# Second attention of a four-part transformer block: order of units in the plan, and PSUM banks of turns

## The chip, the cores and the metric

The kernel runs on one core of one Trainium2 chip. The metric is the device time of one execution in microseconds (us), lower is better. The kernel before has a median of 1533.3 us over 3 runs. The engines are called TensorE (PE in the rows; PEld is its loading of weights), VectorE (DVE), ScalarE (ACT), GpSimd (POOL) and SyncE (SP), each with an instruction queue of its own that it works through in order.

## What is computed

Everything is fp32. The input x is 4 sequences of 512 tokens by 512 values, and the context is 4 by 64 rows of 128 values. Four blocks follow one another, each on a normalised copy and each added to x:

```python
x = x + L0_xattn(_layernorm(x), ctx)   # 16 heads, softmax over the 64 context rows
x = x + L0_ffn(_layernorm(x))          # 512 -> 2048, relu squared, -> 512, one more dense 512x512, layernorm
x = x + L1_xattn(_layernorm(x), ctx)
x = x + L1_ffn(_layernorm(x))

# L1_xattn(q, latent_kv): 16 heads of 32
qp = q @ Wq.T
k, v = split(latent_kv @ Wkv_expand.T)
scores = where(causal, qh @ kh.T / sqrt(32), min)     # 512 x 64 for each head
out = softmax(scores) @ vh                            # back to 512 x 512
return out @ Wout.T

# L1_ffn(x): 64 experts, 4 for each token
top_vals, top_idx = top_k(xf @ w_router.T, 4)
w_tok = softmax(top_vals)
# each expert: its first 64 (token, weight) pairs, in the order of the tokens
g = silu(x_ec @ w_gate); u = x_ec @ w_up; y = (g * u) @ w_down     # 512 -> 384 -> 512
combined = scatter_add(y * w_ec) + (silu(xf @ w_sh_gate) * (xf @ w_sh_up)) @ w_sh_down
```

## The kernel before

**A plan that every engine walks.** `main_plan` (L366) writes out by hand one list of units, such as `("s", b, r)` or `("y", b, st)`. Each engine's program is a loop over this same list with a branch for each kind of unit, so the order of the list is the order of every engine's queue. Semaphores do the rest: an instruction that waits holds up everything that stands behind it on its own engine. No planner and no due times are involved.

**Halves and turns.** Every fp32 product is made of halves: a value is split into a high part, which ScalarE copies out of PSUM, and a low part, which VectorE makes as value minus high part. `three_pass` (L114) multiplies high by high, high by low and low by high. A "turn" is a unit in which TensorE writes a PSUM bank (a transpose through the identity, or a product such as the queries), ScalarE copies the high part (`t_hi` counts) and VectorE subtracts to the low part (`t_dve` counts), which also frees the bank. `own_bank` (L1082) makes TensorE wait until the bank of the turn is free. The two banks of the tile `tb` alternate (`bank`, L760), so a turn waits for the turn before the last; `FREED` names, for each turn, the semaphore that says its bank has been read. Units that are turns, in the second attention: `x` (the normalised x turned, one of its four columns), `q` (queries), `p` (probabilities turned), `vv` (values of the context), `o` (attention output), `rx` (the routed, normalised x turned), `rl` (router logits), `rc` (running counts) and `rt` (tables of tokens and weights). Besides `tb` there are four banks of the tile `acc`, used by the projection `y`, by the feed forward's sum before it and by the shared expert behind it, and two banks `sc` for scores.

**Steps.** The second attention runs in steps t = -2 to 35, eight to a sequence: M = 8, two groups of heads by four tiles of 128 tokens; r is t modulo 8 and b its quotient. `step(t)` (L407) lists the attention's units. In a step stand, in this order: the scores `s` of the item two steps on, the table's second half `tab`, two outputs `o` where r is 0 or 4, the turned probabilities `p`, `soft` (exponential on ScalarE, sum and reciprocal on VectorE, the multiplication that normalises on GpSimd) for the item whose scores stand at the head, `r_scale`, turns of x for the next sequence (r = 0, 1, 1, 2), the residual `res` of the projection of the step before, the queries `q` of the next sequence (r = 3, 4, 6, 7), and the projection `y` of the former sequence's token tile r (r = 0 to 3). VectorE's own first piece of work in `s` is the centring of the scores (it takes the row maximum from them). `ending(g)` (L468) lists the tail of the feed forward ahead, and `routing(g)` (L475) the routing of the former sequence, by lag behind its projection: `rx` 2, `rl` 3, `r_exp`, `rc` and `r_w` 4, `rt` 5; `tab` comes 6 behind, in `step`. A step of the plan is `step(g) + ending(g) + routing(g)`.

**Routing.** `rl` makes the logits of two token tiles; in the same unit VectorE chooses the four best (`choose`, L1680) and GpSimd makes the masks, the running "seen" and the payload of token numbers. `rc` multiplies the masks by a triangle of ones (`cumulate`, L1244) and VectorE ranks (`rank`, L1715). `r_w` weighs (`weigh`, L1706) and finds slots (`slot_columns`, L1724), from which GpSimd makes the payload of weights (L1054). `rt` sums the payloads into tables (`table_of`, L1257), which `tab` copies out (`tabulate`, L1733).

**Projection.** `project` (L1209) writes four groups of three-pass matmuls into `acc[:, st, :]`, one bank for each of the four token tiles, and waits for the residual of the sequence before in the same bank (L1214), long past by then. The residual (L1874) adds the bank to x on VectorE and frees it.

Behind step 35 stands the expert part: six units of the shared expert are spread over the plan's tail, then 64 experts with gathered tokens, gate, up and down products, up to the scatter and the last sums.

## Time and profile before

| what | value |
|---|---|
| median of 3 runs | 1533.3 us |
| lowest and highest | 1531.48 and 1534.61 us |
| the profiled execution, its time | 1530.52 us |
| its span | 1528.7 us |
| TensorE busy | 1417.0 us, 93% of the span |
| VectorE busy | 678.5 us, 44% |
| ScalarE busy | 395.9 us, 26% |
| GpSimd busy | 406.1 us, 27% |
| mean granted clock of TensorE | 0.966 |

The time of an execution is a little longer than the span of its profile, which runs from the first recorded instruction to the last. Busy shares are means over the whole span, and the span holds stages with different limits. The second attention's scores of step 0 start at 803.26 us and the last sequence's second group of outputs (`o`) starts at 1038.49 us. The granted clock is the share of TensorE's full clock that the chip's throttle granted.

### The profile page before, as it was taken

The numbers are of one execution on the slowest core, as the hardware profiler recorded it, in microseconds if no ns is written. First come the engines' busy times: TensorE is split into PE (matmuls) and PEld (weight loads), VectorE is DVE, ScalarE is ACT, GpSimd is POOL, SyncE is SP. The second block draws the span as 40 slices with busy tenths as digits, with TensorE's granted clock in tenths as the row PEclk, the third lists the DMA queues.
The fourth block names the chain that finished last, engine by engine and source line by source line (L and its number), as shares of the span: only waits on it lengthen the run. The fifth ranks groups of instructions, "written<-read, shape, count | busy, mean of one in ns | idle before, by whom it ended". The sixth has DMA issues, their size and how long they took to land.

```text
span 1528.7 us, 18149 instructions
## 1 busy us (share of the span) xinstructions
PE 1417.0 (93%) x6912; PEld 1008.3 (66%) x6912; DVE 678.5 (44%) x1279; ACT 395.9 (26%) x703; POOL 406.1 (27%) x459
## 2 busy tenths in 40 slices
PE   6989999999999999999995888787999999999997
PEld 5668888888888888887773677676444444444444
DVE  3456776765435225225339777673311111111127
ACT  3323333334322212213323343331211111111110
POOL 1001111112215216216324343342222222222215
PEclk9999999998999999989998999998999999999999
DMA  8942222434221001001112231347399999999998
GB/s 253 354 138 66 84 79 79 129 111 121 73 82 55 1 28 56 1 28 42 56 49 98 101 111 56 131 148 290 132 362 397 396 392 397 398 397 398 397 396 312
DMA packets 113205, 274.90 MB, mean 180 GB/s; under 512 B 19552, under 2 KB 36960, under 8 KB 113120
## 3 DMA queue, kind: packets, MB, share of 16 engines
q1 hardware_dynamic: 92784, 232.05, 41.1%
q10 hardware_dynamic: 13456, 25.43, 4.4%
q0 software_dynamic: 6880, 16.26, 4.2%
q8 instruction: 56, 0.92, 0.2%
q14 instruction: 29, 0.24, 0.0%
HBM read 232.02 MB, written 41.68 MB: 179 GB/s over the span
## 4 chain that ended last, share of the span: by engine, by line
PE 75%; DVE 11%; issue 4%; ACT 2%; POOL 1%; DMA 1%; DVEq 0%; ACTq 0%; POOLq 0%
PE sc L1309 10%; PE tb L116 7%; PE tb L118 7%; PE tb L117 7%; PE acc L116 6%; PE acc L118 6%; PE acc L117 6%; PE acc L1333 5%; PE acc L1287 5%; PE sc L118 3%; PE sc L117 3%; PE sc L116 3%; PE acc L1283 2%; PE tb L1091 1%; DVE e_ht L1916 1%
## 5 line engine op out<-in xcount | busy, mean ns | idle before, releaser
L964 POOL TENSOR_TENSOR f_h_lo<-f_h,f_h_hi 128x512 fp32r<-128x512 f32 x64 | 82.7, 1292 | 310.1 <-ACT f_h_hi L1555 310.1
L1913 DVE TENSOR_TENSOR e_h<-e_sg,sc 128x384 f32<-128x384 f32 x32 | 17.7, 554 | 236.3 <-PE sc L1309 236.3
L1827 DVE TENSOR_TENSOR f_h<-f_relu 128x512 f32<-128x512 f32 x64 | 53.8, 841 | 140.9 <-ACT f_relu L1551 135.7
L116 PE MATMUL tb<-f_xt_hi,up_hi 128*128 128x512 f32 x256 | 104.9, 410 | 2.2 <-DVE a_kbd L1856 2.2
L118 PE MATMUL tb<-f_xt_lo,up_hi 128*128 128x512 f32 x256 | 103.4, 404 | 0.0
L117 PE MATMUL tb<-f_xt_hi,up_lo 128*128 128x512 f32 x256 | 103.2, 403 | 0.0
L116 PE MATMUL acc<-dn_hi,f_h_hi 128*128 128x512 f32 x256 | 100.0, 391 | 0.5 <-POOL f_h_lo L964 0.5
L111 POOL TENSOR_TENSOR e_carriers<-ident 1x1 f32<-1x1 f32 x62 | 23.3, 376 | 288.7 <-ACT e_y L1636 284.7
L118 PE MATMUL acc<-dn_lo,f_h_hi 128*128 128x512 f32 x256 | 99.7, 389 | 0.0
L117 PE MATMUL acc<-dn_hi,f_h_lo 128*128 128x512 f32 x256 | 99.6, 389 | 0.0
L1333 PE MATMUL acc<-e_wd,e_ht 128*64 128x512 f32 x384 | 89.4, 600 | 8.1 <-DVE e_ht L1916 8.1
L1309 PE MATMUL sc<-e_wg,e_xgt 128*64 128x384 f32 x512 | 88.3, 487 | 3.8 <-DMA e_wu<-in_L_ffn_w_up 2.9
L1555 ACT CAST f_h_hi<-f_h 128x512 fp32r<-128x512 f32 x64 | 39.8, 621 | 188.1 <-PE acc L118 133.1
L1309 PE MATMUL sc<-e_wu,e_xgt 128*64 128x384 f32 x512 | 88.1, 486 | 0.0
L996 POOL TENSOR_TENSOR z_probs<-z_probs,z_rc 128x512 f32<-128x512 f32 x32 | 34.4, 1076 | 179.9 <-DVE z_rc L1781 179.9
L1309 PEld LDWEIGHTS sc<-e_wg,e_xgt 128*64 128x64 f32 x512 | 37.2, 137 | 56.5 <-issue 52.2
L1551 ACT ACTIVATE f_relu<-tb 128x512 f32<-128x512 f32 x64 | 38.2, 597 | 130.2 <-PE tb L118 130.1
L1309 PEld LDWEIGHTS sc<-e_wu,e_xgt 128*64 128x64 f32 x512 | 37.7, 137 | 44.8 <-issue 40.7
L1636 ACT ACTIVATE e_y<-acc,e_sweight 128x512 f32<-128x512 f32 x30 | 20.6, 687 | 155.2 <-PE acc L1333 155.2
L1025 POOL TENSOR_TENSOR a_probs<-a_probs,a_rc 128x512 f32<-128x512 f32 x32 | 33.4, 1045 | 102.9 <-DVE a_rc L1678 102.9
L116 PEld LDWEIGHTS tb<-f_xt_hi,up_hi 128*128 128x128 f32 x256 | 50.7, 198 | 13.5 <-DVE a_kbd L1856 3.0
L1333 PEld LDWEIGHTS acc<-e_wd,e_ht 128*64 128x64 f32 x384 | 24.7, 136 | 50.8 <-issue 36.6
(277 smaller groups left out, 3362.0 us busy)
## 6 DMA issues: line engine op xcount, KB each, us to landing
e_wd<-in_L_ffn_w_down SPq DMA_DIRECT2D x64, 768.0 KB, 18.9
e_wg<-in_L_ffn_w_gate SPq DMA_DIRECT2D x64, 768.0 KB, 17.9
e_wu<-in_L_ffn_w_up SPq DMA_DIRECT2D x64, 768.0 KB, 20.3
v_d<-f_v ACTq DMA_DIRECT2D x16, 512.0 KB, 4.7
z_v_raw<-v_d SPq DMA_DIRECT2D x64, 128.0 KB, 2.7
o_part<-sums_d SPq DMA_DIRECT2D x16, 512.0 KB, 9.8
sums_d<-zero_row ACTq DMA_DIRECT2D x1, 4352.0 KB, 16.4
f_wq<-in_L_xattn_Wq SPq DMA_DIRECT2D x16, 256.0 KB, 4.7
```

What stands on the lines that cost most here:

```text
L116: pe.matmul(out, l_hi, r_hi, start=first, stop=False)
L117: pe.matmul(out, l_lo, r_hi, start=False, stop=False)
L118: return pe.matmul(out, l_hi, r_lo, start=False, stop=last)
L964: pool.tensor_tensor(h_lo[:, c % 2, :], h_f[:, :], h_hi[:, c % 2, :].bitcast(F32), ALU.subtract)\
L996: pool.tensor_tensor(pr, pr, rc0[:, n % 2, :].unsqueeze(2).to_broadcast([P, HH, L]), ALU.mult)\
L1025: pool.tensor_tensor(pr, pr, rc[:, n % 2, :].unsqueeze(2).to_broadcast([P, GH, L]), ALU.mult)\
L1287: mm = pe.matmul(out, ws[:, k, i * P:(i + 1) * P], rxt[b][:, k, :], start=(k == 0), stop=(k == KT - 1))
L1309: mm = pe.matmul(out[c, 0:EI], xgt[:, q % 2, k, c], weights[(2 * q + j) % NSLOT][:, k, :], start=(k == 0), stop=(k == KT - 1))
L1333: mm = pe.matmul(yb[c, :], ht[:, t, c], wd[(2 * q + j) % NSLOT][:, t, :], start=(t == 0), stop=(t == IT - 1))
L1551: act.activation(relu[:, :], bank(u), ACT.Relu).then_inc(t_act, 1)
L1555: act.copy(h_hi[:, c % 2, :], h_f[:, :]).then_inc(h_hi_done, 1)
L1827: dve.tensor_tensor(h_f[:, :], relu[:, :], relu[:, :], ALU.mult).then_inc(h_done, 1)
```

## The change

No operation of arithmetic is added or left out; units change their places in the plan, and PSUM banks are dealt out in another way.

- The projection `y` of r = 1 to 3 stands directly behind the scores, ahead of the turned probabilities `p`; that of r = 0 directly behind `p`. Before, it was the last unit of TensorE in the step but for the routing.
- The projection uses two of the four banks of `acc` in turn (`st % 2`), so it waits for the residual of the projection two before it.
- Turns have four banks in place of two, from the feed forward's last sum to the last projection: the two of `tb` and banks 2 and 3 of `acc`. `own_bank` waits for the last user of the bank that the turn gets; the first two users of the banks of `acc` wait for all sums of the feed forward. The shared expert's first units wait for residuals and turns that used their banks.
- The low part of the queries becomes a unit `ql` of its own, in the next step behind the scores (for the query made in step 7 it stays in that step).
- The choice with its masks and token payload on GpSimd becomes the unit `pick`, in the step behind that of the logits, behind the centring; the ranking becomes `rank`, in the step behind that of `rc`; weights and slots `r_w` move one step later, directly ahead of `rt`.

The lines left out of the diff name `ql` beside the first sequence's queries, which it doesn't move.

```diff
...
@@ -410,14 +410,24 @@
         out = []
         if t + 2 < STEPS:
             out.append(("s", *divmod(t + 2, M)))
-        n = t - M - 6
-        if n >= 0 and n % M < ST and n % HALF == 1:
-            out.append(("tab", n // M, n % M // HALF))
+        b, r = divmod(t - 1, M)
+        if 0 <= b < LAST and t != M:
+            out += [("ql", b + 1, i) for i, lag in enumerate((3, 4, 6, 7)) if r == lag]
+        out += [("ql", 0, 2)] if t == -1 else []
+        for lag, kind in ((6, "tab"), (5, "rank"), (4, "pick")):
+            n = t - M - lag
+            if n >= 0 and n % M < ST and n % HALF == 1:
+                out.append((kind, n // M, n % M // HALF))
         if t >= ST and t % ST == 0:
             b, g = divmod(t // ST - 1, 2)
             out += [("o", b, 2 * g), ("o", b, 2 * g + 1)]
+        b, r = divmod(t, M)
+        if b >= 1 and 0 < r < ST:
+            out.append(("y", b - 1, r))
         if 0 <= t < STEPS:
             out.append(("p", *divmod(t, M)))
+        if b >= 1 and r == 0:
+            out.append(("y", b - 1, r))
         if t + 2 < STEPS:
             out.append(("soft", *divmod(t + 2, M)))
         n = t - M - 2
@@ -431,9 +441,8 @@
             out.append(("res", n // M, n % M))
         if 0 <= b < LAST:
             out += [("q", b + 1, i) for i, lag in enumerate((3, 4, 6, 7)) if r == lag]
-        out += {-2: [("q", 0, 2), ("a_scale", 1, 1)], -1: [("q", 0, 3), ("a_scale", 1, 2), ("a_scale", 1, 3)]}.get(t, [])
-        if b >= 1 and r < ST:
-            out.append(("y", b - 1, r))
+        out += {-2: [("q", 0, 2), ("a_scale", 1, 1)], -1: [("q", 0, 3), ("ql", 0, 3), ("a_scale", 1, 2), ("a_scale", 1, 3)],
+                M - 1: [("ql", 1, 3)]}.get(t, [])
         if 0 <= b < LAST - 1:
             out += [("a_stats", b + 2, st) for st, lag in enumerate((4, 4, 5, 5)) if r == lag]
             out += [("a_scale", b + 2, st) for st, lag in enumerate((6, 6, 7, 7)) if r == lag]
@@ -474,7 +483,7 @@
 
     def routing(g):
         out = []
-        for lag, kinds in ((1, ("r_stats",)), (5, ("rt",)), (4, ("r_exp", "rc", "r_w")), (3, ("rl",)), (2, ("rx",))):
+        for lag, kinds in ((1, ("r_stats",)), (5, ("r_w", "rt")), (4, ("r_exp", "rc")), (3, ("rl",)), (2, ("rx",))):
             n = g - M - lag
             if n >= 0 and n % M < ST and n // M < NB:
                 b, st = divmod(n, M)
@@ -505,9 +514,10 @@
             units += [("g", b, i), ("u", b, i)]
         units += [("d", b, st) for st in range(ST)]
     plan += [("r_scale", LAST, 2), ("res", LAST, 3), ("r_stats", LAST, 3), ("rx", LAST, 2), ("rl", LAST, 0), ("unit", 0),
-             ("r_scale", LAST, 3), ("rx", LAST, 3), ("r_exp", LAST, 0), ("rc", LAST, 0), ("r_w", LAST, 0), ("unit", 1),
-             ("rl", LAST, 1), ("rt", LAST, 0), ("tab", LAST, 0), ("unit", 2), ("r_exp", LAST, 1), ("rc", LAST, 1),
-             ("r_w", LAST, 1), ("unit", 3), ("rt", LAST, 1), ("tab", LAST, 1), ("slots",), ("unit", 4), ("unit", 5), ("xg", 0)]
+             ("r_scale", LAST, 3), ("pick", LAST, 0), ("rx", LAST, 3), ("r_exp", LAST, 0), ("rc", LAST, 0),
+             ("rank", LAST, 0), ("r_w", LAST, 0), ("unit", 1), ("rl", LAST, 1), ("pick", LAST, 1), ("rt", LAST, 0),
+             ("tab", LAST, 0), ("unit", 2), ("r_exp", LAST, 1), ("rc", LAST, 1),
+             ("rank", LAST, 1), ("r_w", LAST, 1), ("unit", 3), ("rt", LAST, 1), ("tab", LAST, 1), ("slots",), ("unit", 4), ("unit", 5), ("xg", 0)]
     unit = 6
     for q in range(QS):
         plan += [("e_gate", q), ("e_up", q)]
@@ -735,10 +745,15 @@
 
         ACT_FREES, DVE_FREES = ("up", "rx"), ("x0", "q0", "p0", "fx", "kv", "vv", "x", "q", "p", "o", "rc")
         SPLIT = ("x0", "q0", "p0", "fx", "x", "q", "p", "o")
-        TURNS, FREED, HIGH = {}, {}, {}
+        TURNS, FREED, HIGH, BANK, LAST_USE, users = {}, {}, {}, {}, {}, {}
+        banks, wide = (tb[:, 0, :], tb[:, 1, :], acc[:, 2, :], acc[:, 3, :]), 2
         counts = {"act": 0, "dve": 0}
         for u in plan:
             if u[0] in ACT_FREES + DVE_FREES + ("rl", "rt"):
+                n = sum(BANK[v] < wide for v in TURNS) if wide == 2 else len(TURNS)
+                BANK[u] = n % wide
+                LAST_USE[u] = users.get(BANK[u])
+                users[BANK[u]] = u
                 TURNS[u] = len(TURNS)
                 if u[0] == "rl":
                     FREED[u] = (idx_done, (2 * u[1] + u[2] + 1) * HALF)
@@ -752,13 +767,17 @@
                     FREED[u] = (t_dve, counts["dve"])
             if u[0] in SPLIT:
                 HIGH[u] = len(HIGH) + 1
+            if u == ("f_sum", LAST, ST - 1):
+                wide = 4
+            if u == ("y", LAST, ST - 1):
+                wide = 2
         ORDER = list(TURNS)
 
         def full(u):
             return TURNS[u] + 1
 
         def bank(u):
-            return tb[:, TURNS[u] % 2, :]
+            return banks[BANK[u]]
 
         block = ctx.enter_context(nc.Block())
 
@@ -1026,7 +1045,7 @@
                         .then_inc(p_done, 1)
                     if n == 3:
                         pool.memset(zero_row[:, :], 0.0).then_inc(zero_set, 1)
-                elif kind == "rl":
+                elif kind == "pick":
                     n = 2 * u[1] + u[2]
                     pool.wait_ge(hot_done, n + 1)
                     pool.tensor_tensor(mask2[:, :, :, :], hot[:, 0::2, :, :], hot[:, 1::2, :, :], ALU.add)\
@@ -1080,9 +1099,10 @@
         @block.tensor
         def _(pe):
             def own_bank(u):
-                n = TURNS[u]
-                if n >= 2:
-                    pe.wait_ge(*FREED[ORDER[n - 2]])
+                if LAST_USE[u] is not None:
+                    pe.wait_ge(*FREED[LAST_USE[u]])
+                elif BANK[u] >= 2:
+                    pe.wait_ge(sum_done, NB * ST)
                 return bank(u)
 
             def turn_batch(u, xl, k):
@@ -1209,14 +1229,14 @@
             def project(b, st):
                 if st == 0:
                     pe.wait_ge(*FREED[("o", b, KT - 1)])
-                if b == 0:
+                if b == 0 and st < 2:
                     pe.wait_ge(wq_lo_done, 2 * KT)
                     pe.wait_ge(sum_done, LAST * ST + st + 1)
                 else:
-                    pe.wait_ge(res_done, NT + (b - 1) * ST + st + 1)
+                    pe.wait_ge(res_done, NT + b * ST + st - 1)
                 r = slice(st * P, (st + 1) * P)
                 for k in range(KT):
-                    mm = three_pass(pe, acc[:, st, :], ot_hi[:, k, r], ot_lo[k][:, r], wo_hi[:, k, :], wo_lo[:, k, :],
+                    mm = three_pass(pe, acc[:, st % 2, :], ot_hi[:, k, r], ot_lo[k][:, r], wo_hi[:, k, :], wo_lo[:, k, :],
                                     k == 0, k == KT - 1)
                 mm.then_inc(pv_done, 1)
 
@@ -1271,9 +1291,11 @@
                 if n >= 3:
                     pe.wait_ge(u_act, by("gd", n - 2))
                     pe.wait_ge(u_dve, by("u", n - 2))
+                elif n == 0:
+                    pe.wait_ge(res_done, NT + NT)
+                    pe.wait_ge(sh_ld, 48)
                 else:
-                    pe.wait_ge(res_done, NT + LAST * ST + 2 + n)
-                    pe.wait_ge(sh_ld, 48)
+                    pe.wait_ge(*FREED[users[n + 1]])
                 if n == 0:
                     pe.wait_ge(*FREED[("rx", 0, ST - 1)])
                 out = acc[:, 1 + n % 3, :]
@@ -1809,7 +1831,8 @@
                 elif kind == "f_first":
                     for i in range(FIRST):
                         low_weights(i)
-                elif kind in SPLIT:
+                elif kind in SPLIT and kind != "q" or kind == "ql":
+                    u = ("q",) + u[1:] if kind == "ql" else u
                     hi, lo = halves(u)
                     dve.wait_ge(t_hi, HIGH[u])
                     dve.tensor_tensor(lo, result(u), hi.bitcast(F32), ALU.subtract).then_inc(t_dve, 1)
@@ -1875,7 +1898,7 @@
                     b, st = u[1], u[2]
                     dve.wait_ge(a_xr_ld[st], (NB + b + 1) * 16)
                     dve.wait_ge(pv_done, STEPS + b * ST + st + 1)
-                    dve.tensor_tensor(a_xr[:, st, :], acc[:, st, :], a_xr[:, st, :], ALU.add).then_inc(res_done, 1)
+                    dve.tensor_tensor(a_xr[:, st, :], acc[:, st % 2, :], a_xr[:, st, :], ALU.add).then_inc(res_done, 1)
                 elif kind == "r_stats":
                     n = u[1] * ST + u[2]
                     dve.wait_ge(res_done, NT + n + 1)
@@ -1883,13 +1906,13 @@
                 elif kind == "r_scale":
                     if u[1:] == (0, 0):
                         dve.memset(seen[:, 0, :], 0.0).then_inc(seen_done, 1)
-                elif kind == "rl":
-                    choose(u)
+                elif kind == "pick":
+                    choose(("rl",) + u[1:])
                 elif kind == "r_w":
                     weigh(2 * u[1] + u[2])
                     slot_columns(2 * u[1] + u[2])
-                elif kind == "rc":
-                    rank(u)
+                elif kind == "rank":
+                    rank(("rc",) + u[1:])
                 elif kind == "tab":
                     tabulate(u)
                 elif kind == "slots":
```

## Rows read from the trace of the kernel before

**Rows 1.** Busy time by stretch: from:to, length, busy by engine, granted clock, DMA.

```profile
803.26:863.09 59.83, 38.33 (x175) 27.46 (x173) 50.26 (x91) 21.61 (x41) 25.51 (x26) 0.86 0.33 119
871.80:890.10 18.30, 17.07 (x101) 14.81 (x100) 15.45 (x32) 7.66 (x13) 5.71 (x12) 1.00 0.36 123
890.10:906.85 16.75, 12.10 (x76) 9.98 (x75) 12.51 (x30) 6.78 (x12) 6.59 (x14) 0.95 0.22 71
906.85:924.26 17.41, 14.87 (x85) 12.51 (x84) 11.39 (x33) 4.92 (x8) 8.17 (x13) 0.85 0.15 46
924.26:935.87 11.61, 9.85 (x61) 7.64 (x57) 7.51 (x15) 4.87 (x9) 3.04 (x3) 1.00 0.00 0
935.87:954.46 18.59, 17.33 (x102) 14.90 (x101) 15.58 (x32) 7.78 (x13) 5.69 (x12) 1.00 0.32 114
954.46:969.71 15.25, 11.74 (x75) 9.70 (x75) 11.05 (x27) 6.78 (x12) 6.31 (x14) 1.00 0.37 122
969.71:987.81 18.10, 15.57 (x87) 13.02 (x85) 9.99 (x27) 3.50 (x6) 7.33 (x10) 0.81 0.25 87
987.81:999.00 11.19, 9.44 (x55) 7.24 (x52) 6.95 (x14) 2.99 (x6) 2.49 (x2) 1.00 0.37 142
999.00:1012.43 13.43, 13.29 (x78) 11.22 (x77) 11.86 (x25) 5.66 (x9) 4.73 (x11) 1.00 0.17 59
1012.43:1038.49 26.06, 17.37 (x109) 14.59 (x108) 16.67 (x48) 8.05 (x15) 12.14 (x22) 0.80 0.60 213
```

**Rows 2.** Timeline of VectorE, steps 0 to 8: start, length, instruction, [idle before it].

```profile
822.57 0.87 DVE L1863 TENSOR_TENSOR a_vb_lo<-tb,a_vb_hi 64x256 fp32r<-64x256 f32 x2 [1.33 <-ACT a_vb_hi L1537]
...
864.48 0.88 DVE L1863 TENSOR_TENSOR a_vb_lo<-tb,a_vb_hi 64x256 fp32r<-64x256 f32 x2 [0.98 <-ACT a_vb_hi L1537]
```

**Rows 3.** Timeline of TensorE, waits in r = 1 and r = 7.

```profile
874.78 0.66 PE L1091 MATMUL tb<-ident,a_xl 128*128 128x128 f32 x4 [1.23 <-DVE a_pt_lo L1815]
...
920.85 0.66 PE L1184 MATMUL tb<-ident,a_probs 128*128 128x128 f32 x4 [2.54 <-DVE r_tabs L1739]
```

**Rows 4.** Timeline of all engines, one step with r = 2.

```profile
943.34 0.60 PE L1184 MATMUL tb<-ident,a_probs 128*128 128x128 f32 x4
...
943.97 0.59 ACT L1531 CAST a_pt_hi<-tb 128x512 fp32r<-128x512 f32 x1 [3.55 <-PE tb L1184]
...
944.13 0.48 PE L116 MATMUL acc<-a_wo_hi,a_ot_hi 128*128 128x512 f32 x1
...
944.87 0.68 DVE L1815 TENSOR_TENSOR a_pt_lo<-tb,a_pt_hi 128x512 fp32r<-128x512 f32 x1
...
945.66 0.69 DVE L1674 TENSOR_REDUCE a_sm<-a_probs 128x8 f32<-128x512 f32 x1
...
946.66 1.04 POOL L1025 TENSOR_TENSOR a_probs<-a_probs,a_rc 128x512 f32<-128x512 f32 x1 [2.34 <-DVE a_rc L1678]
...
946.83 0.69 DVE L1815 TENSOR_TENSOR a_xt_lo<-tb,a_xt_hi 128x512 fp32r<-128x512 f32 x1 [0.25 <-ACT a_xt_hi L1531]
...
946.97 0.64 PE L1228 MATMUL tb<-ident,r_n 128*128 128x128 f32 x4
...
947.44 0.68 DVE L1878 TENSOR_TENSOR a_xr<-acc,a_xr 128x512 f32<-128x512 f32 x1
```

**Rows 5.** Timeline of all engines, a choice and its masks, r = 7.

```profile
917.58 0.37 DVE L1687 MAX8 r_top<-tb 128x8 f32<-128x64 f32 x2 [2.51 <-PE tb L1240]
...
918.59 0.69 DVE L1701 TENSOR_TENSOR r_hot<-r_eid,r_idxf 128x512 f32<-128x512 f32 x1
...
920.16 0.46 POOL L1037 TENSOR_TENSOR r_mask<-r_mask 128x128 bf16<-128x128 f32 x1
```

**Rows 6.** Timeline of all engines, a ranking and its weights.

```profile
907.83 0.64 DVE L1718 TENSOR_TENSOR r_ranked<-r_hot,tb 128x512 f32<-128x512 f32 x1
...
909.59 0.68 DVE L1728 TENSOR_TENSOR r_slothot<-r_eid,r_rankk 128x512 f32<-128x512 f32 x1
```

**Rows 7.** Timeline of GpSimd, a payload of weights.

```profile
971.16 1.44 POOL L1054 TENSOR_TENSOR r_payload<-r_hot,r_w 128x512 f32<-128x512 f32 x1 [0.43 <-DVE r_w L1712]
```

More of the change, by code:

```diff
@@ L379, in feed_forward @@
             11: [("kv", 0), ("a_stats", 1, 0)], 12: [("kv", 1), ("kv", 2), ("a_stats", 1, 1)],
-            13: [("kv", 3), ("q", 0, 0), ("a_stats", 1, 2)], 14: [("zero", 4), ("a_stats", 1, 3)],
-            15: [("q", 0, 1), ("zero", 5), ("a_scale", 1, 0)]}
[2 rows of a table added]
         out = [("gate", b)]
```

2 rows, old and new, of the table between are left out of this document.

## The prediction

> **What bounds the kernel now.** I read the page's shares by engine first, then the chain of work that ended last, the list of TensorE's waits, the timelines of TensorE, VectorE, ScalarE and GpSimd through the second attention, and last the busy time between chosen scores. The page says that TensorE is the busiest engine by far; the chain shows where that is not enough. In the expert part behind the attention the chain is matmul after matmul, so what the attention's steps win or lose moves the end by as much. In the steps themselves TensorE and VectorE hand work to and fro. [rows 1] cut that stretch: the first sequence's steps (59.83 us), then per sequence steps r = 1 to 3, r = 4 and 5, r = 6 and 7, and the next r = 0 (r is the step's number modulo 8; each window starts with the scores of its first step). In the first window VectorE is busy 50.26 us and TensorE only 38.33: VectorE is close to the bound. In the next four (64.07 us) TensorE is busy 53.89, VectorE 46.86: nobody is the bound, and a step's length is the longest chain through both. In r = 1 to 3 TensorE is nearly full (17.07 of 18.30, 17.33 of 18.59, 13.29 of 13.43): there nothing is to be won, only lost.
>
> **Four banks.** A turn waits until the turn before the last has been copied and split; with four it waits on the fourth before. In the first window that wait holds TensorE back, and VectorE then waits for copies that come late: five waits of 1.33, 1.28, 2.07, 2.34 and 0.98 us, 8.0 in all (the first and the last of the five in [rows 2]). All five sources (values, turned probabilities, two queries, values) sit behind a bank wait; with four banks I find none of the banks late, and VectorE runs through: **-8.0**. It cannot be more than the window's idle 9.6, nor less than nothing. The new banks are free only after the feed-forward sum, so the first x turn starts some 2 us later; VectorE is busy beyond it with that sum, which hides it. In later periods the bank waits that go are those in r = 1 (1.23 us behind the turned probabilities), r = 7 (2.54 behind the table), [rows 3], and shorter ones in r = 4; what takes their place is below. The Trainium skill (Perfetto Trace Analysis, Matmuls) has independent matmul groups rotate through different PSUM banks, so that the evacuation of one overlaps the next; by it the waits would go everywhere and the time would fall. The first window agrees; for the rest I weigh it as a rival.
>
> **Projection ahead of the probabilities, in two banks.** In r = 2 and 3 the projection now starts right behind the scores, but it needs the accumulator of the projection two before, which VectorE frees in the residual of the step before. VectorE works in order: that residual stands behind the low part of the step's turned probabilities, the softmax sum and the low parts of x. And the probabilities are now turned behind the projection. So one projection's start hangs on the former one's. By [rows 4]: projection 2.8 (944.13 to 946.97); turn to copy 0.63; copy 0.59; low part and wait for the exponential 0.79; sum and reciprocal 0.85 (the multiplication that they release starts 1.00 after the sum); residual 0.68; hand-over 0.1: 6.4 us, and 0.61 more for each x between, 7.65 in r = 1 and 7.05 in r = 2. TensorE has under 5 us of its own in such a cycle, so it waits 2 to 3 us at the projections of r = 2 and r = 3, and the scores and turns queued behind them wait too. From the scores of r = 1 to those of r = 4: 0.7 + 7.65 + 7.05, then projection 2.8, turn 0.4, queries 2.8, routed turn 0.4: 21.8 against 18.30 and 18.59: +3.5 and +3.2. In the last sequence no x and no queries: 0.7 + 6.4 + 6.4 + 5.8 (projection, turn, and a routed turn that waits for ScalarE's copy, exponential and scaling, now behind the late turn): 19.3 against 13.43: +5.9. Together **+12.6**; from below, were the residual early each time, -1.2 twice.
>
> **Low part of the queries, choice and ranking behind the centring.** No instruction is added; they change places in VectorE's queue, the masks with them on GpSimd. In r = 4, with the bank waits gone, the step is TensorE's own work: scores 0.75, two outputs 2.8, turn 0.45, queries 2.8, logits 1.8, routed turn 0.45, 9.0 us, whatever VectorE does. In r = 5 the cumulating matmul needs the masks, which GpSimd makes from the choice: from the scores 0.9, centring 1.3, low part 0.6, choice 1.7 (917.58 to 919.28), masks 1.35 (to 920.62, [rows 5]), so 5.8, where it had the step before to be made in; with the routed turn 6.45. r = 4 and 5 together 15.45 against 16.75 and 15.25: -1.3 and +0.2. In r = 6 and in the next r = 0 the table matmul now follows the weights in the same step. r = 6: scores 1.15, centring 1.3, ranking 1.3, low part 0.6, sum 0.85; then on GpSimd the step's multiplication (1.04, queued ahead) and the payload (1.44): 7.6 where TensorE has 4.1 to do; table and logits 3.75: 11.4. The ranking is 907.83 to 909.11, weights and slots end at 910.27 [rows 6, 7]. r = 7: centring, low part, table, choice, masks: 6.2, its wait moved from the tables to the masks. Together 17.7 against 17.41 and 18.10: +0.3 and -0.4. r = 0 at 924: projection at 5.4 behind centring, low part, ranking and two output parts, x at 8.2, its low part to 10.0, weights 10.5, payload 12.0, table 13.9 against 11.61: +2.3; at 988, without x, +0.1. The remainder (1012 to 1038.5): r = 4 wins 1.2, the routing loses about 0.5: -0.7. The sum, with the banks' share in these steps: -1.3 + 0.2 + 0.3 - 0.4 + 2.3 + 0.1 - 0.7 = **+0.5**. Bounds: if the payloads were ready in time, the waits of 3.5 in the two r = 6 would not be there, -7 and so -6.5; if the new waits come and the table's 2.54 in the two r = 7 stays as well, +5.6.
>
> **At nothing.** The shared units' new waits ask for residuals and turns that end well before the first unit, behind the logits. No DMA moves: the loads hang on units that keep their order on SP's queue, the stores on the routed turns. GpSimd's masks move between the same two multiplications; the next multiplication starts up to 1.5 us later, covered by the two steps until its turn.
>
> **Clock.** The granted clock falls where TensorE was half idle before: 0.86 in the first window with 21.5 us idle, 1.00 in r = 1 to 3, 0.85 and 0.81 in r = 6 and 7 behind the pauses of r = 5. (64.07 us of the first full period: 0.95, so 3.4 us of full-speed work lost, with 10.2 idle.) With about 20 us idle a period (by the waits above: projections 5, masks 7, payloads 7, outputs 1.5) I expect a loss as in the first window, some 5 us more per period, half of it inside waits that are there anyway: **+4** over the periods. Bounds 0 (as now) and +10 (all on the path).
>
> **Sum.** -8.0 + 12.6 + 0.5 + 4 = +9 us. The profiled execution took 1530.5 (its span 1528.7 and 1.8 around it), so 1539.5; it stands 2.8 below the median of the runs, 1533.3, and I give the median: **1542**.
>
> **Rivals.** *The banks win everywhere* (22%): if VectorE gets to the residual before the scores of r = 2 and 3 are through, the projections do not wait, and -2.4 stands for +12.6, nothing for the clock: 1533.3 - 10 = 1523. It decides at one point, whether the cycle of [rows 4] is shorter than TensorE's own 5 us. For it: most of TensorE's waits in the list are for a low part that frees a bank. Against it: the order of VectorE's queue, which the change leaves. This is the skill's rule on rotating banks at work. *They cancel* (14%): the payloads are ready in time (-6.5 in place of +0.5) and the clock stays: -8.0 + 12.6 - 6.5 = -2, so 1531 to 1535 as the cycle comes out. *The clock too* (17%): the pauses at the projections take the clock down in r = 2 and 3 as well, and the slow matmuls lie in that chain: the +10 above and 2 more for each of the three sequences' projections in place of +4, so +21 at most and 1550 as its middle (+17). *The forecast* (47%): 1537 to 1547.
>
> The measurement tells 0.2% (3 us) from no change, as the runs spread over 3. Faster 22%, same 14%, slower 64%. The range reaches from the banks' rival (1524) to the clock's (1551) and leaves out about 2 in 10, half of the first rival and half of the last.
>
> **What would show it.** From the scores of step 0 to those of step 8: some 52 us, VectorE nearly without waits, no turn waiting for a low part. In r = 2 and 3 the first projection matmul waits 2 to 3 us for VectorE's residual (a_xr), which today never appears among TensorE's releasers; r = 1 to 3 takes 21 to 22 us. The cumulating matmul waits 4 to 5 us in r = 5 and 2 in r = 7; the table matmul waits 3 to 4 us for the payload in r = 6 and in the second r = 0. The expert part is as long as before. I am wrong if the projections find their banks free, or if VectorE in the first window still waits for ScalarE.

## The result, and the profile after

The changed kernel takes **1551.85 us** (median of 4 runs, 1549.34 to 1555.59) against 1532.6 us for the kernel before (4 runs, 1531.48 to 1534.61): a ratio of 1.0128, with a 95% interval from 1.0112 to 1.0145. The direction was forecast. The size was not: +19 us where +9 was said, and the time lies just above the range's upper end of 1551.

The profiled executions differ by 21.6 us (spans 1550.3 and 1528.7). The kernels are the same up to the second attention, and its first scores start at 791.75 us after and 789.45 us before; so 2.3 of the 21.6 are older than the change. From those scores to the last outputs it is 266.73 us (to 1058.48) against 249.04 (to 1038.49): +17.7. The rest, 1.6, lies behind. Nearly all that there is to find stands in one view, the busy time by stretch, which answers to [rows 1]. Columns: from:to, length, busy by engine with instructions, the clock granted to TensorE, DMA. The first line runs from the scores of step 0 to those of step 8 (below: steps 0 to 8), the second is step 8 (r = 0), then r = 1 to 3, 4 and 5, 6 and 7, the next r = 0, and so on; the last one ends at the last sequence's second group of outputs.

```profile
805.56:856.23 50.67, 34.72 (x175) 25.92 (x173) 48.29 (x89) 21.23 (x41) 25.16 (x25) 0.90 0.39 140
856.23:864.58 8.35, 7.39 (x41) 6.05 (x39) 5.99 (x12) 3.92 (x8) 2.09 (x2) 1.00 0.13 30
864.58:886.34 21.76, 17.78 (x104) 14.94 (x102) 14.72 (x30) 7.56 (x14) 5.23 (x11) 1.00 0.27 84
886.34:902.28 15.94, 11.28 (x75) 10.03 (x75) 13.99 (x34) 7.18 (x13) 5.80 (x15) 0.92 0.38 133
902.28:921.47 19.19, 14.63 (x85) 12.22 (x84) 11.82 (x33) 5.29 (x9) 7.17 (x11) 0.89 0.05 15
921.47:937.46 15.99, 11.08 (x59) 9.31 (x57) 7.54 (x15) 4.61 (x9) 4.94 (x6) 0.89 0.00 0
937.46:959.25 21.79, 17.81 (x101) 14.97 (x101) 14.27 (x29) 6.97 (x13) 5.20 (x11) 1.00 0.22 73
959.25:974.84 15.59, 10.92 (x76) 9.68 (x75) 11.91 (x30) 7.18 (x13) 5.45 (x14) 1.00 0.52 179
974.84:996.98 22.14, 17.42 (x85) 14.94 (x85) 10.87 (x27) 3.88 (x7) 5.88 (x8) 0.77 0.16 52
996.98:1008.60 11.62, 9.02 (x55) 7.26 (x52) 7.53 (x14) 2.62 (x6) 4.94 (x6) 1.00 0.35 137
1008.60:1031.21 22.61, 16.78 (x78) 13.84 (x77) 11.99 (x25) 5.34 (x9) 4.65 (x11) 0.85 0.10 35
1031.21:1058.48 27.27, 16.41 (x108) 14.64 (x108) 16.59 (x47) 7.96 (x15) 10.89 (x20) 0.78 0.57 203
```

Read the lengths against [rows 1]. The first sequence's steps won 9.2 us, and VectorE is busy 48.3 of 50.7 there. Each r = 1 to 3 lost: 3.5, 3.2 and 9.2. Each r = 6 and 7 lost, 1.8 and 4.0, and the step r = 0 of the second period 4.4. Then read the granted clock beside them: 0.77 in the second r = 6 and 7, 0.89 in that r = 0, and 0.85 in r = 1 to 3 of the last sequence, which had 1.00 before.

Of VectorE's five waits for late copies, the first and last of which stand in [rows 2], only the last is left, at 0.27 us in place of 0.98 (timeline of VectorE; columns: start, length, instruction, and in brackets the idle time before it and what ended it):

```profile
857.62 0.88 DVE L1886 TENSOR_TENSOR a_vb_lo<-tb,a_vb_hi 64x256 fp32r<-64x256 f32 x2 [0.27 <-ACT a_vb_hi L1559]
```

TensorE's timeline through the second period shows what stands in the place of the waits of [rows 3].

```profile
934.00 3.53 PE L1284 MATMUL acc<-r_payload,r_slothot 128*64 128x128 f32 x16 [3.48 <-POOL r_payload L1073]
...
945.61 0.50 PE L116 MATMUL acc<-a_wo_hi,a_ot_hi 128*128 128x512 f32 x1 [2.15 <-DVE a_xr L1901]
...
951.07 0.72 PE L1248 MATMUL tb<-ident,r_n 128*128 128x128 f32 x4 [1.56 <-ACT r_n L357]
...
952.77 0.50 PE L116 MATMUL acc<-a_wo_hi,a_ot_hi 128*128 128x512 f32 x1 [0.27 <-DVE a_xr L1901]
...
974.21 0.19 PE L1271 MATMUL tb<-r_seen,r_ones 128*128 128x64 bf16 x1 [4.67 <-DVE a_pt_lo L1838]
...
983.95 2.59 PE L1284 MATMUL tb<-r_payload,r_slothot 128*64 128x128 f32 x16 [3.12 <-POOL r_payload L1073]
...
993.64 0.50 PE L116 MATMUL acc<-a_xt_hi,a_wq_hi 128*128 128x512 f32 x1 [1.44 <-DVE a_q_lo L1838]
```

The projection (945.61) waits for VectorE's residual a_xr, as forecast. In r = 3 most of that wait stands one place earlier, at the routed turn (951.07), which waits for ScalarE. The cumulating matmul waits 4.7 us; the row names the low part a_pt_lo, but the masks it needs come from GpSimd just then (the last ends at 974.12). The tables (934.00, 983.95) wait for the payload. Their 16 matmuls took 1.96 before; here they take 3.53 and 2.59, because the clock falls at the wait ahead of them. It does not fall at each wait: the table of the first r = 6, behind a wait of 2.73 us, took 1.93.

The chain of [rows 4] is best seen in the last sequence, where nothing stands between its links (timeline of TensorE, ScalarE and VectorE, r = 1 to 3):

```profile
1012.17 0.60 PE L1204 MATMUL tb<-ident,a_probs 128*128 128x128 f32 x4
...
1012.81 0.59 ACT L1553 CAST a_pt_hi<-tb 128x512 fp32r<-128x512 f32 x1 [10.48 <-PE tb L1204]
...
1013.43 0.69 DVE L1838 TENSOR_TENSOR a_pt_lo<-tb,a_pt_hi 128x512 fp32r<-128x512 f32 x1 [2.21 <-ACT a_pt_hi L1553]
...
1014.04 0.68 DVE L1696 TENSOR_REDUCE a_sm<-a_probs 128x8 f32<-128x512 f32 x1
...
1014.87 0.65 DVE L1901 TENSOR_TENSOR a_xr<-acc,a_xr 128x512 f32<-128x512 f32 x1
...
1015.57 0.63 PE L116 MATMUL acc<-a_wo_hi,a_ot_hi 128*128 128x512 f32 x1 [1.84 <-DVE a_xr L1901]
...
1022.60 1.10 PE L1248 MATMUL acc<-ident,r_n 128*128 128x128 f32 x4 [2.00 <-ACT r_n L357]
...
1023.36 0.56 PE L116 MATMUL sc<-a_kbd,a_q_hi 128*128 128x256 f32 x1
```

Projection, turn, copy, low part, sum, residual, projection: from the first projection's start at 1009.42 to the second's at 1015.57 it is 6.15 us, where the forecast had 6.4. But the second projection's matmuls start 0.43 us apart in place of 0.23 (half rate: 1.2 GHz in place of 2.4), and the routed turn and the scores behind it are slow too.

### The profile page after: what moved, and what is told of

The parts are those of the page before. It is cut to its first block, busy times and chain, and to the rows that moved or that the text cites. A ratio compares the mean times of both kernels' runs of the same rounds, so it can differ in the third digit from the quotient of the medians.

```text
span 1550.3 us, 18145 instructions
## 1 busy us (share of the span) xinstructions
PE 1418.6 (92%) x6912; PEld 1013.5 (65%) x6912; DVE 679.0 (44%) x1279; ACT 394.7 (25%) x703; POOL 406.7 (26%) x459
## 4 chain that ended last, share of the span: by engine, by line
PE 74%; DVE 11%; issue 4%; ACT 2%; POOL 2%; DMA 1%; DVEq 0%; ACTq 0%; POOLq 0%
PE sc L1331 10%; PE acc L116 7%; PE acc L118 7%; PE acc L117 6%; PE tb L116 6%; PE tb L118 6%; PE tb L117 6%; PE acc L1355 5%; PE acc L1309 5%; PE sc L118 3%; PE sc L117 3%; PE sc L116 3%; PE acc L1305 2%; DVE e_ht L1939 1%; PE tb L1111 1%
## 5 line engine op out<-in xcount | busy, mean ns | idle before, releaser
L111 POOL TENSOR_TENSOR e_carriers<-ident 1x1 f32<-1x1 f32 x62 | 23.3, 376 | 289.2 <-ACT e_y L1658 285.1
L1355 PEld LDWEIGHTS acc<-e_wd,e_ht 128*64 128x64 f32 x384 | 24.7, 136 | 50.7 <-issue 36.6
```

The source lines that it names most:

```text
L1355: mm = pe.matmul(yb[c, :], ht[:, t, c], wd[(2 * q + j) % NSLOT][:, t, :], start=(t == 0), stop=(t == IT - 1))
```

## The experiments

Each was timed beside the kernel before, which took 1531.7 to 1532.9 us. The table gives medians, and from each profile the time from the second attention's first scores to the last outputs ("attention"), which leaves out the differences ahead of it.

| kernel | median us | attention us |
|---|---|---|
| before | 1532.6 | 249.0 |
| changed | 1551.85 | 266.7 |
| changed, projection back | 1524.28 | 243.5 |
| changed, residual early | 1541.99 | 259.7 |
| changed, routing and low parts back | 1531.52 | 251.4 |
| four banks and two accumulators only | 1513.55 | 230.4 |
| two accumulators only | 1531.17 | 247.6 |
| projection and choice back | 1525.6 | 243.6 |
| projection, ranking, weights, low parts back | 1516.05 | 233.9 |
| changed, projection of r = 0 back | 1544.19 | 263.7 |
| four banks only, with added matmuls | 1510.69 | 226.7 |
| four banks only, low parts moved | 1515.72 | 233.5 |
| changed, added matmuls in the last sequence | 1553.2 | 271.2 |
| changed, added matmuls in all new waits | 1539.57 | 257.0 |

**Projection back.**

```diff
-        if b >= 1 and 0 < r < ST:
-            out.append(("y", b - 1, r))
...
-        if b >= 1 and r == 0:
-            out.append(("y", b - 1, r))
...
+        if b >= 1 and r < ST:
+            out.append(("y", b - 1, r))
```

> The changed kernel with the projection back at its old place behind the queries; two accumulator banks, four turn banks and all other moves stay. Theory 1 (the loss in r = 1 to 3 is the projection that stands ahead of the turned probabilities and so waits for a residual that VectorE does behind their low part): TensorE no longer waits for a residual, r = 1 to 3 take 18.3, 18.6 and 13 to 15 us again instead of 21.8, 21.8 and 22.6, and the time falls by about 16 us from 1551.9 to 1536 (1533 to 1540). Rival (two accumulator banks are too few, wherever the projection stands): the projection goes on waiting for the residual, and the time stays above 1547.

Measured: 1524.28 us, ratio to before 0.9953 [0.9939, 0.9966]. Theory 1 stands, and two accumulators are enough. The gain (27.6 us) is larger than expected: r = 1 to 3 take 17.1 and 17.2 us, less than before, since the bank wait of r = 1 in [rows 3] is gone as well; in the second period's r = 0, 4.4 us come back (windows of r = 1 to 3, of that r = 0, and of r = 1 to 3 of the last sequence):

```profile
859.28:876.38 17.10, 17.09 (x101) 14.74 (x100) 14.82 (x31) 7.56 (x13) 5.74 (x13) 1.00 0.40 135
...
913.08:924.70 11.62, 9.48 (x60) 7.69 (x57) 7.53 (x15) 4.50 (x9) 4.94 (x6) 1.00 0.00 0
...
990.20:1003.61 13.41, 13.31 (x78) 11.20 (x77) 11.86 (x25) 5.66 (x9) 4.73 (x11) 1.00 0.17 59
```

**Residual early.**

```diff
+        n = t - M - 1
+        if n >= 0 and n % M < ST:
+            out.append(("res", n // M, n % M))
         b, r = divmod(t, M)
         if b >= 1 and 0 < r < ST:
             out.append(("y", b - 1, r))
```

> The changed kernel with one move: VectorE's residual stands directly behind the centring, ahead of the low part of the turned probabilities; the projection stays ahead of them. Theory 1 (it is VectorE's order that makes the projection late): the projection finds its bank free and 8 to 13 us come back, 1539 to 1544; in the last sequence the routed turns still wait about 2 us for ScalarE. Rival (the late turn of the probabilities itself is what costs, since copy, exponential and sum come behind it): less than 4 us, 1548 or more.

Measured: 1541.99 us, 1.0066 [1.0045, 1.0087]. VectorE's order is the cause of the projection's wait: no projection waits for a residual any more, and r = 1 to 3 take 18.8, 18.8 and 19.1 us. That is worth 9.9 us, of the 27.6 that the projection's old place gives. The last r = 1 to 3 is still 5.6 above before, with the routed turns waiting for ScalarE.

**Routing and low parts back** (ranking, weights, choice and the queries' low part, in the steps and in the plan's tail).

```diff
-        for lag, kind in ((6, "tab"), (5, "rank"), (4, "pick")):
+        for lag, kind in ((6, "tab"),):
...
-        for lag, kinds in ((1, ("r_stats",)), (5, ("r_w", "rt")), (4, ("r_exp", "rc")), (3, ("rl",)), (2, ("rx",))):
+        for lag, kinds in ((1, ("r_stats",)), (5, ("rt",)), (4, ("r_exp", "rc", "rank", "r_w")), (3, ("rl", "pick")), (2, ("rx",))):
...
-            out += [("q", b + 1, i) for i, lag in enumerate((3, 4, 6, 7)) if r == lag]
+            out += [(kind, b + 1, i) for i, lag in enumerate((3, 4, 6, 7)) if r == lag for kind in ("q", "ql")]
```

> The changed kernel with choice, ranking, weights and the queries' low part at their old places; projection ahead, two accumulators and four turn banks stay. Theory 2 (the routing behind the centring makes masks and payloads late for TensorE): the waits of 3 to 5 us at the cumulating and table matmuls go, with the slow matmuls behind them, and r = 4 to 7 and r = 0 lose 11 to 13 us, so 1539 to 1541. Rival (those waits only moved time that the projections or the clock take anyway): under 4 us, 1548 or more. The first sequence's steps stay at about 51 us.

Measured: 1531.52 us, 0.9995 [0.9979, 1.0012]. Theory 2 stands, again with more than expected: the tables' waits are gone in the full periods, and r = 6 and 7 fall to 14.2 and 13.2 us, below the 17.4 and 18.1 of [rows 1]. The cumulating matmul of r = 5 still waits 3.3 and 2.1 us.

**Four banks and two accumulators only** (both edits above together).

> Only the four turn banks and the projection in two accumulators; projection, choice, ranking, weights and low parts at their old places. If the parts add up (banks -9 in the first sequence's steps, nothing lost elsewhere): 1523 (1519 to 1527), faster than before. Rival (four banks win only together with the moves, or the two accumulators cost by themselves): 1530 or more.

Measured: 1513.55 us, 0.9881 [0.9857, 0.9904]. Faster than before, by more than the parts were thought to be worth. The first sequence's steps with the step behind them give 8.1 us (60.4 against 68.5), as forecast. The rest comes from later periods, most in r = 6 and 7 (windows of both periods):

```profile
896.66:911.32 14.66, 14.66 (x86) 12.50 (x84) 10.59 (x32) 5.02 (x8) 6.79 (x12) 0.82 0.15 54
...
953.98:967.39 13.41, 13.41 (x86) 11.58 (x84) 9.10 (x25) 3.61 (x6) 5.14 (x8) 0.90 0.30 107
```

TensorE no longer waits there (14.66 busy of 14.66); what is left to win is the clock (0.82 and 0.90). The two parts overlap: undone alone, projection and routing give 27.6 and 20.3 us; undone together they give 38.3.

**Two accumulators only.**

```diff
             if u == ("f_sum", LAST, ST - 1):
-                wide = 4
+                wide = 2
```

> The kernel with only four turn banks and two accumulators (it took 1513.6), with two turn banks in place of four: against the kernel before only the projection's accumulators differ. If the four turn banks alone carry the gain of 19 us, the time is that of before, 1530 to 1535, with the first sequence's steps at 59 to 60 us again. Rival (the two accumulators or their waits are part of it): 1515 to 1528.

(The shared expert's waits for turns in the banks of `acc`, which hold none here, are left out as well.) Measured: 1531.17 us, 1.0000 [0.9986, 1.0014]. The four turn banks alone are worth 17.6 us. In this profile steps 0 to 8 took 57.6 us, where 59 to 60 were expected: in a single profile such a stretch can be some 2 us off.

**Which part of the routing.** Projection back, and the choice back too:

```diff
-        for lag, kind in ((6, "tab"), (5, "rank"), (4, "pick")):
+        for lag, kind in ((6, "tab"), (5, "rank")):
...
+        for lag, kinds in ((1, ("r_stats",)), (5, ("r_w", "rt")), (4, ("r_exp", "rc")), (3, ("rl", "pick")), (2, ("rx",))):
```

> The changed kernel with the projection back (it took 1524.3), and the choice with its masks back in the step of the logits; ranking, weights and low parts stay moved. Theory 2a (the late ranking and weights cost, the late choice costs little): the cumulating matmul's wait of 4.7 us shrinks, r = 4 and 5 gain under 2 us each period, the table's waits of 3 to 3.5 us stay, 1520 to 1525. Rival 2b (the late choice costs most): 1513 to 1518.

Measured: 1525.6 us, 0.9950 [0.9932, 0.9968], no gain: 0.6 above theory 2a's range and far from the rival's. The cumulating wait did shrink, from 4.7 to 2.4, and r = 4 and 5 take 14.3 us in place of 15.9. But r = 6 and 7 gave it back (22.65 in place of 20.81): the table waits 3.84 us (3.46), the query of r = 7 waits 2.52 (1.67), and the clock is lower (0.81, from 0.85):

```profile
881.45:895.73 14.28, 11.51 (x75) 10.08 (x75) 12.42 (x30) 6.68 (x12) 6.47 (x14) 0.94 0.27 82
895.73:918.38 22.65, 16.30 (x85) 13.76 (x84) 12.23 (x34) 5.02 (x8) 8.91 (x13) 0.81 0.10 35
```

Projection back, and ranking, weights and low parts back:

```diff
-        for lag, kind in ((6, "tab"), (5, "rank"), (4, "pick")):
+        for lag, kind in ((6, "tab"), (4, "pick")):
...
+        for lag, kinds in ((1, ("r_stats",)), (5, ("rt",)), (4, ("r_exp", "rc", "rank", "r_w")), (3, ("rl",)), (2, ("rx",))):
```

> The changed kernel with the projection back (it took 1524.3), and ranking, weights and the queries' low part at their old places; only the choice stays behind the centring of the next step. Theory 2a: the table's waits and the slow table and logits matmuls behind them go, r = 6 and 7 take 13 to 15 us in place of 20.8 and 20.7, 1511 to 1516. Rival 2b: 1520 or more.

Measured: 1516.05 us, 0.9897 [0.9874, 0.9919], at the upper end of theory 2a's range: r = 6 and 7 take 15.7 and 15.4 us, a little more than its 13 to 15, and no table waits in the full periods. The run moves ranking, weights and low parts together, so it does not share the gain out among them.

**Projection of r = 0 back.**

```diff
-        if b >= 1 and r == 0:
-            out.append(("y", b - 1, r))
...
+        if b >= 1 and r == 0:
+            out.append(("y", b - 1, r))
```

> The changed kernel with one move undone: the projection of r = 0 behind x instead of directly behind the turned probabilities. Theory 3 (in r = 0 the projection ahead makes x late, x's low part makes the weights late on VectorE, and the table waits for their payload): the step r = 0 of the second period takes 11.6 us in place of 16.0, the table's wait there falls from 3.5 to about 1.2, 1545 to 1549. Rival (the late ranking alone sets that wait): no change, 1550 to 1554.

Measured: 1544.19 us, 1.0099 [1.0065, 1.0132], just under the range. Theory 3 stands for the step, which takes 11.6 us again in place of 16.0. The attention as a whole is only 3.0 us shorter in this profile, so what else makes up the 7.7 us of the medians is not shown. The step's gain shows at its table, which waits 1.16 us and runs at full clock (TensorE's timeline), where it waited 3.48 and ran slow:

```profile
929.41 1.93 PE L1284 MATMUL acc<-r_payload,r_slothot 128*64 128x128 f32 x16 [1.16 <-POOL r_payload L1073]
```

**Matmuls added, four banks only.**

```diff
+                if u[1] < LAST and u[2] == 0:
+                    pe.wait_ge(res_done, NT + u[1] * ST + 3)
+                    for _ in range(8):
+                        pe.matmul(acc[:, 0, :], wo_hi[:, 0, 0:P], wo_hi[:, 0, :], start=True, stop=True)
                 pe.wait_ge(mask_done, n + 1)
```

> The kernel with only four turn banks and two accumulators (1513.6), with eight matmuls of 128x512 added in each r = 5, ahead of the wait of 2 to 3.3 us for the masks; nobody reads what they write. Theory 4 (the clock falls because TensorE was idle there, and the slow matmuls behind it lie on the path): granted clock 1.0 in place of 0.82 and 0.90 in r = 6 and 7, which take 12 to 13 us in place of 14.7 and 13.4; with the tail 3 to 6 us less, 1508 to 1511. Rival (the slow matmuls are hidden behind VectorE, or the added ones cost their own 1.8 us): 1513 to 1518.

Measured: 1510.69 us, 0.9851 [0.9835, 0.9867], the fastest of all, though its interval just overlaps that of four banks alone. The windows of r = 6 and 7 (each split at r = 7) carry the reading; they show the clock at 1.00, and 12.8 and 12.2 us:

```profile
897.93:906.55 8.62, 8.07 (x59) 6.99 (x58) 6.88 (x19) 3.69 (x6) 5.16 (x8) 1.00 0.28 94
906.55:910.69 4.14, 4.14 (x29) 3.47 (x29) 3.84 (x14) 1.22 (x2) 1.90 (x5) 1.00 0.00 0
...
953.08:961.11 8.03, 8.03 (x59) 6.99 (x58) 5.33 (x12) 2.39 (x4) 3.52 (x4) 1.00 0.58 194
961.11:965.24 4.13, 4.13 (x30) 3.47 (x29) 3.83 (x14) 1.22 (x2) 1.89 (x5) 1.00 0.00 0
```

The remainder behind them, which got the same eight, stayed at 26.65 us (26.66 without), at a clock of 0.77.

**Low parts moved, four banks only.**

```diff
+        b, r = divmod(t - 1, M)
+        if 0 <= b < LAST:
+            out += [("ql", b + 1, i) for i, lag in enumerate((3, 4, 6)) if r == lag]
```

> The kernel with only four turn banks and two accumulators (1513.6), with the low part of the queries of r = 3, 4 and 6 behind the next step's centring, as in the change; that of r = 7 stays, choice and ranking too. If the move pays in the first sequence's steps (50.7 + 8.4 against 49.7 + 10.8 us to the scores of r = 1) and costs nothing elsewhere: 1 to 2 us less, 1511 to 1513. Rival (in r = 7 the query's bank waits for the low part of r = 6, 1.4 to 1.7 us in each later period): 1514 to 1517.

Measured: 1515.72 us, 0.9885 [0.9868, 0.9901]. The rival holds: 1.8 us are won in steps 0 to 8 with the step behind, but r = 6 and 7 take 18.4 and 17.7 us, and the query of r = 7 waits for the low part of the one before it, whose bank it needs (TensorE's timeline, first period):

```profile
907.77 0.80 PE L116 MATMUL tb<-a_xt_hi,a_wq_hi 128*128 128x512 f32 x1 [2.50 <-DVE a_q_lo L1836]
```

**Matmuls added to the changed kernel, last sequence.**

```diff
+            def keep(t, count):
+                pe.wait_ge(s_free, STEPS + t + 2)
+                for _ in range(count):
+                    pe.matmul(sc[:, (t + 1) % 2, :], wo_hi[:, 0, 0:P], wo_hi[:, 0, :], start=True, stop=True)
...
+                if (b, st) == (LAST - 1, 2):
+                    keep((b + 1) * M + st, 7)
...
+                if u[1:] in ((LAST - 1, 0), (LAST - 1, 1)):
+                    keep((u[1] + 1) * M + u[2] + 2, 8)
```

> The changed kernel (1551.9) with seven matmuls added ahead of the projection's wait in r = 2 of the last sequence and eight ahead of each wait of its first two routed turns, into the score bank that is free; nobody reads what they write. Theory 4: the slow projection and scores go at full clock, r = 1 to 3 of the last sequence take 19.5 to 21 us in place of 22.6, so the clock's share of that loss is 2 to 3 us and the rest is waits; 1548 to 1551. Rival (the waits alone make the 22.6, the slow matmuls lie inside them): 22 to 23 us, 1551 to 1553.

The stretch did as theory 4 said: 19.43 us (1014.39 to 1033.82) in place of 22.61, at a clock of 1.00. So 3.2 of its 9.2 us are clock, and the waits alone come to 6.0. The time did not follow: 1553.2 us, 1.0121 [1.0093, 1.0149], above the ranges of both. In this profile the clock fell more elsewhere, where nothing was added (24.2 us in the second r = 6 and 7, in place of 22.1). This run does not settle the clock's whole share; the next does.

**Matmuls added in all new waits.**

```diff
+            def spin(b, count):
+                if count:
+                    pe.wait_ge(res_done, NT + b * ST + ST)
+                for _ in range(count):
+                    pe.matmul(acc[:, 1, :], wo_hi[:, 0, 0:P], wo_hi[:, 0, :], start=True, stop=True)
...
+                spin(u[1], {(0, 0): 16, (1, 0): 16, (2, 0): 16, (2, 1): 8}.get(u[1:], 0))
                 pe.wait_ge(mask_done, n + 1)
...
+                spin(u[1], {(0, 0): 10, (1, 0): 10, (2, 0): 10, (0, 1): 12, (1, 1): 4}.get(u[1:], 0))
                 pe.wait_ge(slot_hot_done, n + 1)
```

> The changed kernel (1551.9) with matmuls that nobody reads added inside its new waits: seven and eight twice in r = 2 and 3 of the last sequence as in the run before, 16 ahead of each wait for the masks in r = 5, 8 in r = 7 of the last sequence, 10 ahead of each table in r = 6, 12 and 4 ahead of the tables of r = 0. All are shorter than the wait they stand in. Theory 4 (what the prediction missed is the clock: the waits are as forecast, and the matmuls behind them run at half clock): granted clock 1.0 in r = 4 to 7, r = 6 takes 11 to 12 us in place of 12.8 and 15.1, the second period's r = 0 about 14.4 in place of 16.0, r = 1 to 3 of the last sequence 19.4 in place of 22.6; 1540 to 1546. Rival (the waits are longer than forecast and the clock lies inside them): 1549 or more, and the windows as they were.

Measured: 1539.57 us, 1.0047 [1.0032, 1.0062]: 12.3 us less than the changed kernel, by matmuls whose results nobody reads; that is just under the range. Not all are shorter than their wait: the 16 in r = 5 end 5.6 us after the turn ahead of them (1.67 of wait, 3.93 of matmuls), where the wait was 4.7, so r = 4 and 5 take 0.5 and 0.8 us more than in the changed kernel. Windows: r = 6, r = 7 and the next r = 0 behind the first sequence, r = 6 of the next period, and r = 1 to 3 of the last sequence:

```profile
904.42:916.31 11.89, 10.35 (x68) 8.86 (x68) 6.33 (x16) 3.81 (x6) 5.42 (x8) 1.00 0.06 23
916.31:922.71 6.40, 4.55 (x29) 3.50 (x29) 5.14 (x16) 1.50 (x3) 1.36 (x3) 1.00 0.00 1
922.71:937.08 14.37, 12.21 (x71) 9.90 (x68) 7.54 (x15) 4.60 (x9) 4.94 (x6) 1.00 0.01 1
...
975.22:987.11 11.89, 10.36 (x70) 8.87 (x68) 5.73 (x11) 2.40 (x4) 3.77 (x4) 1.00 0.24 80
...
1005.13:1024.52 19.39, 19.04 (x100) 15.32 (x100) 11.81 (x25) 5.35 (x9) 4.59 (x11) 1.00 0.13 41
```

Without them r = 6 was 12.78 us at a clock of 0.83 and 15.07 at 0.73:

```profile
902.28:915.06 12.78, 10.05 (x58) 8.71 (x57) 6.68 (x17) 3.80 (x6) 5.81 (x8) 0.83 0.07 22
...
974.84:989.91 15.07, 11.95 (x59) 10.54 (x58) 5.73 (x11) 2.39 (x4) 4.52 (x5) 0.73 0.24 77
```

## Why the prediction was wrong, point by point

**The step that failed is the clock's term.** It said "+4 over the periods. Bounds 0 (as now) and +10 (all on the path)". Holding the clock up in the new waits gives back 12.3 us of the time and 9.7 of the attention (266.7 against 257.0): about the upper bound, where 4 was counted. Not all of it is the change's: 2.9 of the 9.7 lie in the remainder, where the kernel before had a clock as low (0.80). No run holds the clock in the kernel before, so what the change alone adds is not known to the microsecond.

The reason given for +4 was that half of the loss would lie "inside waits that are there anyway". In three stretches it does not: the clock falls at the wait, and the slow matmuls come behind it, on the path. A stretch's length times what its clock lacks of 1 is an estimate of the full-speed time lost in it. In the second r = 6 that is 4.1 us, and 3.2 came back with the clock held; in the second period's r = 0 it is 1.8, and 1.6 came back; in the last r = 1 to 3 it is 3.4, and 3.2 came back. In the first r = 6 (0.9 of 2.2) and in the remainder (2.9 of 6.0) half or more does lie inside waits. The amount was wrong the other way: the first full period lost 5.1 us of full-speed work, where the kernel before lost 3.4, so the loss rose by 1.7 and not by 5. But the forecast's lengths of r = 6, 7 and 0 were mostly added up from rows at full speed (table and logits 3.75), so the term had to carry the whole loss on the path, and not half of its rise.

The slow matmuls on the path are, in r = 6, the scores that start the chain to the payload and, in the second period, the table and the logits (2.59 and 3.68 us); in r = 0 the table (3.53); in the last sequence a projection, a routed turn and the scores. So the rival *The clock too* (17%, 1550) is what happened, in part at other places than it named, and that its 1550 lies so near is partly luck. It had the clock fall at the projections of all three sequences; in this profile it stayed at 1.00 in r = 1 to 3 of the first two periods. In four other profiles with the projection ahead (routing back, r = 0 back, and both with matmuls added to the changed kernel) it did fall there in the first period, at the projection's wait of r = 2, and r = 1 to 3 took 23.3 or 23.4 us. One of the four (window of r = 1 to 3 in the run with matmuls added in all new waits, none of which stands in this window):

```profile
864.71:888.02 23.31, 19.33 (x103) 16.06 (x101) 14.69 (x30) 7.55 (x14) 5.18 (x11) 0.93 0.26 79
```

Ahead of the two r = 6 TensorE waits 4.7 us for VectorE and GpSimd, and the clock there is 0.83 and 0.73. The Trainium skill (TensorE: Matmul & The Clock Gate, HAM oscillation) tells of a kernel in which each wait for a transfer lets the clock fall, so that the next piece starts slow every time; this trace agrees for these long waits, and not for each wait (the table behind 2.73 us ran at full speed).

**Without the clock** the sum was 1538.4 (1533.3 - 8.0 + 12.6 + 0.5), and the run that holds it took 1539.57. That they agree so well is partly luck, as single stretches miss by up to 1.5 us either way. By stretches, against before:

| term | forecast | changed kernel | clock held |
|---|---|---|---|
| steps 0 to 8 | -8.0 | -9.2 | -9.2 |
| r = 1 to 3, three times | +3.5, +3.2, +5.9 | +3.5, +3.2, +9.2 | +5.0, +3.2, +6.0 |
| r = 4 and 5 | -1.3, +0.2 | -0.8, +0.3 | -0.4, +1.1 |
| r = 6 and 7 | +0.3, -0.4 | +1.8, +4.0 | +0.9, +0.2 |
| r = 0 (second, third) | +2.3, +0.1 | +4.4, +0.4 | +2.8, +0.4 |
| remainder to the last outputs | -0.7 | +1.2 | -1.7 |

(In the last column the first r = 1 to 3 ran at a clock of 0.93, with nothing added there, and the added matmuls of r = 5 outlast their wait.)

**Four banks.** The -8.0 came out at -9.2, or -9.5 with step 8, in which the last of the five waits lies; with nothing else moved it is -8.1 with step 8. VectorE runs through, as said, but not because no bank is late: the query at 840.68 still waits 1.69 us for the moved low part of the query before it, and VectorE is busy all the same. That the later bank waits turn into others in this order was right as well. *The banks win everywhere* was a rival because the projections might have found their banks free; they did not. But the gain it spoke of is there as soon as projection and routing stand where they stood: four banks alone are worth 17.6 us. The Trainium skill (Perfetto Trace Analysis, Matmuls) says that independent matmul groups should rotate through different PSUM banks: the run with four banks alone agrees (1531.17 to 1513.55), the change as a whole does not (1551.85).

**Projection.** The cycle of [rows 4] was forecast at 6.4 us and measured at 6.15, and the change of VectorE's order alone removes the projection's wait. In r = 3 the wait stands at the routed turn (1.56 for r_n) and not at the projection (0.27); the length is the same. The prediction's step for r = 0 (projection, then x, its low part, weights, payload, table) is what the run with that projection back shows; 1.6 of its 4.4 us are the slow table.

**Routing.** The waits of 4 to 5 us in r = 5 came as said (4.7), those of 3 to 4 at the tables nearly so (2.7 to 3.5). In r = 7, where 2 us were forecast at the cumulating matmul, it waits only 0.17: ahead of it the query waits 1.4 to 1.7 us for the moved low part of the query before it, a bank wait that the prediction did not see. The sum did not suffer: with the clock at 1.00 the step is about as long as forecast (6.4 against 6.2).

## What to carry to other kernels

Price a new wait on TensorE twice: the wait, and what runs at half clock behind it. An order in which one engine's release stands behind another's late input can turn extra buffers into nothing (1531.52 us with four banks and the projection ahead, 1532.6 before), so try the buffers alone first: here four PSUM banks without the moves took 1513.55 us, and 1510.69 with eight matmuls that nobody reads in each r = 5.

## What was not expected of the hardware

Matmuls that nobody reads can shorten a kernel: 16 of 128x512 where a wait of 4.7 us had been, and smaller groups in the others, took 12.3 us off (1551.85 to 1539.57).

The clock is not the same in each profile of the same work. r = 1 to 3 of the first period took 21.8 us at a clock of 1.00 in the changed kernel and 23.3 at 0.93 in the one with matmuls in the other waits, which has none there. r = 6 and 7, with the same units in the same order in four profiles (changed, residual early, r = 0 back, matmuls in the last sequence), took 19.2 to 22.1 us in the first period and 19.2 to 24.2 in the second, at clocks from 0.90 down to 0.65. So the changed kernel's profile is one draw of several, and a difference of 2 us in one stretch of two profiles shows little without the row that explains it.

The second attention's first scores start between 785.9 and 791.9 us in the fourteen profiles, though all kernels do the same work in the same order up to there. The lag between the kernel before and the changed one is 1.4 us at 35 us, 3.9 at 100, 2.3 at 370, 3.9 at 470 and 2.3 from 690 on: it comes and goes, so a single profile's span carries some us that no change made.
